# Three split halves, eight ring slots and an earlier post-processing step in a Chebyshev graph kernel

## What was changed

The ring has eight slots of 1 MB instead of seven, and the split buffers three halves (1 MB less for `a_high` and `a_low` together) instead of four. In the first sweep `post` stands one item earlier in each row. In the third sweep, for block rows 7 to 15, it stands at position 1 (behind the second block), where it stood behind the split of the third split block (`lower[2]`). `again_at` and `late_at` are as they were; the upward sweep's positions are unchanged.

```diff
-SLOTS = 7
-HALVES = 4
+SLOTS = 8
+HALVES = 3
 OPEN = 4
...
-        rows.append(Row(DOWN, r, items, rows[-1] if rows else None, turn_at=turn_at, post_at=turn_at + 2,
+        rows.append(Row(DOWN, r, items, rows[-1] if rows else None, turn_at=turn_at, post_at=turn_at + 1,
                         again_at=turn_at + 1, late_at=turn_at + 3))
...
         if r < OPEN + 3:
             row.again_at, row.late_at = items.index(lower[3]) + 1, len(items) - 1
         else:
+            row.post_at = 1
             row.again_at, row.late_at = items.index(lower[2]), items.index(lower[4]) + 1
```

## What the kernel has to compute

```python
def _L0_gnn_ref(x, L_tilde, weights, bias):
    T_prev = x
    out = T_prev @ weights[0]
    T_curr = L_tilde @ x
    out = out + T_curr @ weights[1]
    for k in range(2, 4):
        T_next = 2.0 * (L_tilde @ T_curr) - T_prev
        out = out + T_next @ weights[k]
        T_prev, T_curr = (T_curr, T_next)
    return out + bias

def _L1_gnn_ref(t, x, A):
    Ax = A @ x
    outer = 0.01 * jnp.sum(x * Ax, axis=1, keepdims=True)
    return 1.0 - 0.1 * x - outer

x = _layernorm(x + _L0_gnn_ref(x, adj, weights, bias), axis=-1)
x = _layernorm(x + _L1_gnn_ref(t, x, adj), axis=-1)
```

## Where the time went without the edit

| what | before |
|---|---|
| median time | 1813.04 us |
| profiled execution: time / span | 1812.64 / 1810.8 us |
| TensorE busy | 1681.6 us (93%) |
| VectorE busy | 1027.4 us (57%) |
| ScalarE busy | 816.5 us (45%) |
| loaded | 676.70 MB, mean 374 GB/s |
| 200 to 400 us: TensorE busy, granted clock, DMA share, GB/s | 193.34 us, 0.99, 1.01, 411 |
| 400 to 600 us | 200.00 us, 1.00, 0.99, 393 |
| 800 to 1000 us (upward sweep) | 200.00 us, 1.00, 0.96, 368 |
| 1200 to 1400 us (third sweep) | 185.37 us, 0.96, 0.91, 368 |
| 1400 to 1600 us | 182.26 us, 0.94, 0.92, 364 |
| 1600 to 1811 us | 178.97 us, 0.97, 0.89, 363 |

### One profiled run, no edit

How to read it: one execution, slowest core, us unless ns; L and a number is a source line. 1 busy time by engine, 2 the same in 40 slices (tenths; PEclk the granted TensorE clock), 3 DMA queues, 4 the chain that set the end, 5 groups by cost and what they waited for, 6 DMA issues and landing times.

```text
span 1810.8 us, 18964 instructions
## 1 busy us (share of the span) xinstructions
PE 1681.6 (93%) x7600; PEld 1071.7 (59%) x7600; DVE 1027.4 (57%) x1114; ACT 816.5 (45%) x877; POOL 47.3 (3%) x85
## 2 busy tenths in 40 slices
PE   5889999999999998999999998999898988898986
PEld 1234455566777776788888863565555655565432
DVE  0022233466677776788888844665445565566345
ACT  0011233355566665677777742444334453454210
POOL 4200000000000000000000000000000000000000
PEclk9999999999999999999999999999999999999999
DMA  9999999999999897799999998899999989999996
GB/s 380 414 403 413 413 414 413 412 412 408 399 388 377 353 349 290 291 370 356 363 389 371 368 379 332 365 380 383 373 361 361 364 354 374 360 360 385 380 421 273
DMA packets 96680, 676.70 MB, mean 374 GB/s; under 512 B 11344, under 2 KB 13392, under 8 KB 14928
## 3 DMA queue, kind: packets, MB, share of 16 engines
q1 hardware_dynamic: 93152, 671.13, 92.8%
q10 hardware_dynamic: 3440, 4.36, 0.7%
HBM read 673.35 MB, written 2.10 MB: 373 GB/s over the span
## 4 chain that ended last, share of the span: by engine, by line
PE 73%; DMA 18%; DVE 5%; ACT 2%; issue 1%; DVEq 1%; SPq 1%; ACTq 0%
DMA a_ring<-a_blocks 18%; PE acc L583 17%; PE acc L585 16%; PE acc L587 16%; PE acc L595 10%; PE spare L608 5%; PE side L595 2%; PE turned L666 2%; DVE a_low L766 2%; PE turned L698 1%; ACT a_high L430 1%; PE acc L608 1%; PE turned L659 1%; DVEq L828 1%; SPq L409 0%
## 5 line engine op out<-in xcount | busy, mean ns | idle before, releaser
L766 DVE TENSOR_TENSOR a_low<-a_ring,a_high 128x1024 fp32r<-128x1024 f32 x708 | 851.0, 1226 | 413.3 <-ACT a_high L430 395.5
L430 ACT ACTIVATE a_high<-a_ring 128x1024 fp32r<-128x1024 f32 x708 | 735.8, 1057 | 539.3 <-DMA a_ring<-a_blocks 302.9
L583 PE MATMUL acc<-a_high,operand 128*128 128x512 f32 x1416 | 569.1, 402 | 27.0 <-DVE a_low L766 19.8
L585 PE MATMUL acc<-a_low,operand 128*128 128x512 f32 x1416 | 557.6, 394 | 0.0
L587 PE MATMUL acc<-a_high,operand 128*128 128x512 f32 x1416 | 557.2, 393 | 0.0
L595 PE MATMUL acc<-a_ring,raw 128*64 128x512 f32 x640 | 313.4, 625 | 64.7 <-DVE operand L782 37.3
L583 PEld LDWEIGHTS acc<-a_high,operand 128*128 128x128 f32 x1416 | 269.6, 190 | 123.2 <-DVE a_low L766 36.3
L595 PE MATMUL side<-a_ring,raw 128*64 128x512 f32 x696 | 325.8, 623 | 0.0
L587 PEld LDWEIGHTS acc<-a_high,operand 128*128 128x128 f32 x1416 | 269.3, 190 | 58.0
L585 PEld LDWEIGHTS acc<-a_low,operand 128*128 128x128 f32 x1416 | 269.7, 190 | 53.1
L595 PEld LDWEIGHTS acc<-a_ring,raw 128*64 128x64 f32 x640 | 82.3, 141 | 240.7 <-issue 138.6
(11 more groups left out here) (80 smaller groups left out, 609.8 us busy)
## 6 DMA issues: line engine op xcount, KB each, us to landing
a_ring<-a_blocks SPq DMA_DIRECT2D x638, 1024.0 KB, 8.8
x_turned<-x_cols SPq DMA_DIRECT2D x16, 128.0 KB, 14.3
raw<-x_rows ACTq DMA_DIRECT2D x4, 512.0 KB, 8.0
out<-total ACTq DMA_DIRECT2D x8, 256.0 KB, 9.4
w_all<-weights ACTq DMA_DIRECT2D x2, 64.0 KB, 19.8
bias_all<-bias ACTq DMA_DIRECT2D x1, 32.0 KB, 23.9
```

The source lines that it names most:

```text
L430: act.activation(a_high[:, n % HALVES, :], a_ring[:, b.slot, part], ACT.Copy).then_inc(s_high, 1)
L583: nc.tensor.matmul(acc[:, row.place, :], rounded, a_high[:, n % HALVES, part], start=first and t == 0, stop=False, skip_group_check=True)
L585: nc.tensor.matmul(acc[:, row.place, :], rounded, a_low[:, n % HALVES, part], start=False, stop=False, skip_group_check=True)
L766: nc.vector.tensor_tensor(a_low[:, n % HALVES, :], a_ring[:, b.slot, part], a_high[:, n % HALVES, :], ALU.subtract).then_inc(s_low, 1)
```

## Timing with the edit

The edit saved 0.51% of the run time.

| what | before | after |
|---|---|---|
| median time | 1813.06 us (5 runs) | 1804.02 us (1802.59 to 1806.58, 5 runs) |
| ratio, 95% interval | | 0.9949 (0.9934 to 0.9963) |
| span of the profiled execution | 1810.8 us | 1802.7 us |
| last upward gather at | 1067.18 us | 1098.10 us |
| last gather of the third sweep at | 1705.69 us | 1698.33 us |

The account below looks back on a forecast made before the run. The prediction took the kernel to be bound by TensorE and the loads together. From 1813 us it subtracted 38 us of gain and added 25 us of loss, giving 1800 us, with a range of 1780 to 1822 us.

Parts of the forecast that it names:

- both sums, gain and loss: Whole kernel: the predicted gains together, 38 us, and the predicted losses together, 25 us.
- The nine waits of the third sweep for the normalised operand, 37.3 us, go.: Third sweep: with the norm at position 1, under two paired blocks, nearly all 37.3 us of TensorE's waiting goes.
- 10 us from the clock, and 12 us given back to the loads.: Third sweep: 10 us gained from the granted clock, 12 us lost because loads that used the gaps need other time.
- The eighth slot is worth 3 us.: Load ring: the additional slot gains some 3 us.
- Each of 13 upward rows loses about 1.6 us, 20 us in all.: Upward sweep: two waiting halves no longer hide ScalarE's late restart; 13 rows lose about 1.6 us each, 20 us.
- A few us more for the late copies of the other sweeps, 5 us.: Sweeps other than the upward: late copies cost a few us more where blocks are split, 5 us.
- the way to the other side: Strongest slower case: loads take back 25 us, not 12; late copies and norms stall TensorE 12 us more; 1825 us.
- The forecast of the sign: Whole kernel: faster with chance 0.72, within 0.2% with 0.08, slower with 0.20.

## Review

### Why the time moved by 9 us, and which steps of the prediction held

The main cause is a near-balance of two large effects. Moving the norm ahead makes the kernel 52 to 55 us faster: with its move alone it took 1758.2 us, ratio 0.971, and with both earlier positions 1755.6 us, ratio 0.969. Giving up the fourth half of the split buffers takes 52 us of that back (with three halves and still seven slots 1808.4 us, ratio 0.998). The eighth slot, bought with that half, returns 4 to 6 us. Together 1804.0 us, where 1800 had been predicted.

The end was predicted well, but not each term: both sums, gain and loss, were more than 20 us too small. That these errors cancelled was luck.

- *The nine waits of the third sweep for the normalised operand, 37.3 us, go.* They did, all nine. The cause was read rightly: VectorE runs its list in order, and the norm stood behind the split of a block that had yet to land. The Trainium skill says in "PSUM — Partial Sum Buffer", section "Engine vs sequencer instructions", that the queues of ScalarE and VectorE are strictly first in, first out; the trace agrees, with VectorE idle for 8.74 us while a finished row's norm lay behind the split.
- *10 us from the clock, and 12 us given back to the loads.* This pair was mis-sized, in its second term above all. With the norm's move alone the third sweep went from 638.5 to 585.6 us, 52.9 us, which is 15.6 us more than the waits. The granted clock went from 0.96 and 0.94 to 1.00 in both windows from 1200 to 1600 us. After eight of the nine waits the multiplies of the next step had taken 3.4 to 3.6 us where they take 1.82 us now; that adds up to 13.9 us, so the 10 us for the clock were near. Nothing was given back: the waits for loads from 1200 us on were 11.8 us before, 7.4 us with the norm's move alone and 11.8 us with both moves, while the rate in the two windows rose from 368 and 364 GB/s to 404 to 414. The average DMA share of 0.91 was no limit there; it rose to 0.98 and more.
- *The eighth slot is worth 3 us.* 4 to 6 us, so nearly right, but only beside the early norm. With the norm late the same slot was worth 38 us (1863.0 against 1825.1 us), and the waits for the operand fell from 37.0 to 17.2 us. The slot and the norm's move cure the same wait; their gains don't add. That the block which held up the norm landed one load earlier is the likely way. The size fits (2.2 us less in each of nine rows), but the loads of these rows were not followed.
- *Each of 13 upward rows loses about 1.6 us, 20 us in all.* The mechanism was right and the total near: the sweep lost 21.8 us. But the rows were fewer and cheaper. TensorE waited for the late splits 11 times, 13.9 us in all, where it had not waited before. The waits for the operand of the last rows grew by 3.8 us (7.0 to 10.8), and the rest is open; a slower pace of the split blocks (2.76 us against 2.72 each) may be in it. The handover was tested: with VectorE's raw sums half a block earlier, ScalarE's wait for them fell from 1.62 to 0.32 us, the waits for the splits from 13.9 to 0.7 us, and the sweep became 12.9 us shorter.
- *A few us more for the late copies of the other sweeps, 5 us.* This is the step that failed; stalls from every late copy stood only in the way to the other side, at 12 us. The first sweep lost 9.1 us, and by the two kernels that differ in the fourth half alone the third sweep lost 15.5 us (602.6 against 587.1 us): 25 us, five times the forecast. What the trace shows of it is a wait that the kernel before did not have in these two sweeps. The late copies are ScalarE's copies of a finished row's last products, which TensorE then turns. TensorE reaches that turn about 1 us before ScalarE has made them, nine times in the third sweep (8.5 us; 0.2 us with four halves) and four times in the first (3.9 us; none before). ScalarE makes them behind the rounding of a half that needs a free buffer, and with three halves that buffer comes half a block later. This part was read from the program and the traces and not tested by an experiment of its own, and it covers about half of the 25 us. Waits for VectorE's splits in the third sweep (3.4 us) cover a little more; the slower pace could be at most some 5 us in each sweep, an estimate (0.04 us in each of 120 blocks), and the rest stays open.

The sum was 38 us won and 25 us lost; measured were about 60 (55 + 4 to 6) and 52. The forecast of the sign rested on the difference of two numbers, each of them more than 20 us too small.

### What to carry to other kernels

Don't judge a buffer between engines in the steady state, where three halves kept nearly the pace of four (2.76 against 2.72 us a block) and still cost 52 us. Compare the lead that it gives with the interruptions of every engine in the chain, in every stage: what exceeds the lead makes the next engine wait, row after row. When one change cures a wait in two ways at once, here a step moved ahead and a deeper ring, measure each alone: the one may be nearly worthless beside the other, and paid for with something that is not.

### What the runs showed of the hardware

A pause of TensorE cost more than its own length here. Before, with nine waits of up to 6.2 us, the granted clock was 0.96 and 0.94 in the two windows from 1200 to 1600 us. With the buffers changed and the norm left late, eight waits of at most 3.6 us (17.2 us in total) left it at 0.99 and 1.00. In the kernel before it was 0.56 in the stretch from 1522 us, right behind one of the waits, near the lower of the two levels, 1.2 GHz, while TensorE was listed as busy throughout:

```profile
1512.00:1517.00 5.00, 3.10 (x16) 0.79 (x12) 2.48 (x3) 3.06 (x3) 0.00 (x0) 1.00 0.89 324
1517.00:1522.00 5.00, 0.74 (x2) 0.30 (x4) 4.10 (x10) 1.24 (x2) 0.71 (x1) 0.76 0.98 397
1522.00:1527.00 5.00, 5.00 (x14) 2.24 (x11) 1.67 (x2) 0.00 (x0) 0.60 (x1) 0.56 0.99 380
```

The price shows in the length of the matmuls: between 1500 and 1600 us those of line 595 take from 592 ns up to 1117 ns. In the kernel before, the same eight multiplies take 1.82 us from their start to the next step ahead of a pause (first two lines) and 3.49 us behind one (last two):

```profile
1563.99 0.59 PE L595 MATMUL acc<-a_ring,raw 128*64 128x512 f32 x1
1565.81 0.20 PE L641 MATMUL acc<-zero 128*128 128x64 bf16 x1
...
1584.59 1.11 PE L595 MATMUL acc<-a_ring,raw 128*64 128x512 f32 x1 [5.06 <-DVE operand L782]
...
1588.08 0.50 PE L583 MATMUL acc<-a_high,operand 128*128 128x512 f32 x1
```

The step behind the wait took 3.4 to 3.6 us in eight of the nine rows. With the buffers changed and the norm late it took longer than 1.87 us behind two of the eight waits. The Trainium skill says in "TensorE: Matmul & The Clock Gate", section "What's actually happening", that the clock is gated by how busy TensorE has been of late; this trace agrees, with 0.56 behind the gap and 1.00 ahead of it.
